# Third-order feature crossing on one core: sixteen shifted tiles of x for layer 1, one layout of h1, stacked tiles for two chunks, ring of four for the split parts

## The chip, the cores and the metric

One core of one Trainium2 chip runs the kernel. The metric is the device time of one launch in microseconds (us), the median of three runs. The engines are TensorE (PE; its weight loads are PEld), VectorE (DVE), ScalarE (ACT), GpSimd (POOL) and SyncE (SP), which here issues the DMAs. Each engine works through its own list of instructions in order and waits on semaphores.

## The reference

For 512 samples with 32 fields and 32 columns each, three layers are computed. `h` is x at first; half of each layer's outputs goes on as `h`, the other half is summed over the columns and returned.

```python
for i, (W, b) in enumerate(zip(Ws, bs)):          # W0: 128 x 1024, W1: 128 x 2048, W2: 1 x 2048
    z = jnp.einsum('bhd,bmd,ohm->bod', h, x, W.reshape(O, H, F))
    z = jax.nn.relu(z + b[None, :, None])
    if i < n_layers - 1:
        h, direct = (z[:, :half, :], z[:, half:, :])
    else:
        direct = z
    directs.append(direct)
return jnp.sum(jnp.concatenate(directs, axis=1), axis=-1)
```

## The kernel before, in words

Samples and columns are flattened to 16384 columns and worked in 32 chunks of 512. Every product of a row of `h` with a row of x becomes one partition of a 128x512 tile, and TensorE contracts the tiles with the weights. Layer 0 needs 4 tiles a chunk plus a small stacked one, layer 1 needs 16.

A **granule** (i, j) is the unit of work: four tiles in one place of the ring `prod` (five places, `RING`). j = 0 is layer 0 for chunk i+1 (accumulated in `acc0`), j = 1 to 4 are the four quarters of layer 1 for chunk i (accumulated in `acc1`). TensorE takes (i,0), a stacked matmul (L333), (i,1) to (i,4), then (i+1,0), and so on. Each end of a granule adds one to `granule_done`; granule n-4 of granule (i,3) is (i-1,4), since a chunk has five.

Of a granule's four tiles some are multiplied whole in f32 (L252, two records each), the others are split: ScalarE copies them rounded (`hi`, L515), GpSimd takes the rest (`lo`, L505), and TensorE needs three fast matmuls (hi by w_hi, hi by w_lo, lo by w_hi; L257, L258, L270). `SPLIT` says how many of j = 0 to 4 go through GpSimd: 3, 2, 3, 2, 3. Of j = 3 one tile more is split by VectorE: its product goes to PSUM (`multiply_d`, L378), ScalarE rounds it (`hi_d`, L520), VectorE subtracts (`make_lo_d`, L385).

VectorE makes the products (`multiply`, L372); before granule n it waits for the end of n-5, whose place it overwrites. Layer 1 needs h1 of the chunk on all partitions in two arrangements: ScalarE writes the first with two operations of 64 partitions (L535) and the second with four of 32 (L540); x comes in eight shifted tiles, four near and four far, and each is used with both arrangements. The stacked tile (16 products, three times over 96 partitions) is made once a chunk (L450, L524, L419).

ScalarE's order in chunk i (from chunk 4 on): hi of (i,0); second arrangement; stacked tile; `leave_direct0`; hi of (i,1) and (i,2); `copy_fields`; hi of (i,3) and `hi_d`; then `leave_hidden1(i-1)` (L556) and `leave_direct1(i-1)` (L561), which empty `acc1` of the chunk before; hi of (i,4); first arrangement of chunk i+1. TensorE must have both of these before it overwrites `acc1`:

```python
elif i:
    pe.wait_ge(h2_ready, i)          # L341, ahead of granule (i,1)
    pe.wait_ge(direct1_ready, i)     # L342
```

SP loads near tiles of chunk i+3 after (i,3) is multiplied and far tiles of chunk i+2 after (i,4). After every even chunk's (i,3), TensorE runs layer 2 of two chunks (L305).

## Time and profile before

| | us |
|---|---|
| median of three runs (lowest, highest) | 525.31 (525.24, 526.82) |
| the profiled execution, whole | 525.03 |
| its span, first to last instruction | 523.1 |
| TensorE busy | 508.2 |
| GpSimd busy | 479.0 |
| VectorE busy | 459.2 |
| ScalarE busy | 446.1 |

The profiled execution has 1.9 us around its span. TensorE's granted clock is 0.999 of full speed. A busy TensorE is read with care: matmuls are pipelined and the end of a record is modelled, so its pace is read from the starts of the records.

### The profile page before, as it was taken

What the parts mean: (1) busy time and instruction counts of PE and PEld (TensorE: products, weight loads), DVE (VectorE), ACT (ScalarE), POOL (GpSimd) and SP (SyncE); (2) the same over time, 40 slices, a digit from 0 to 9 for tenths busy, and PEclk for the clock granted to TensorE, in tenths of its full rate; (3) what the DMA queues carried; (4) which work ended last, traced back from release to release, by engine and by line L of the source; (5) the groups of instructions that cost most, each with busy time, mean ns of one, the idle gap of its engine ahead of it and who ended that gap; (6) DMA issues with size and microseconds to landing.
All of it is one profiled execution on the core that took longest, in us unless ns stands there. A gap on an engine that the chain in (4) does not pass through costs nothing.

```text
span 523.1 us, 5439 instructions
## 1 busy us (share of the span) xinstructions
PE 508.2 (97%) x1890; PEld 346.3 (66%) x1890; DVE 459.2 (88%) x346; ACT 446.1 (85%) x542; POOL 479.0 (92%) x164
## 2 busy tenths in 40 slices
PE   3989999999999999999999999999999999999996
PEld 1356766767667676766767676677666767676674
DVE  4899898989989899998989999999898989999762
ACT  1789989898998989889898998989899898998951
POOL 0399999999999999999999999999999999999991
PEclk9999999999999999999999999999999999999999
DMA  7945555342555424455433455534355542442000
GB/s 268 415 198 202 202 212 200 138 165 111 208 202 210 184 96 158 177 211 202 171 154 107 192 202 211 200 112 159 143 211 202 203 165 91 178 187 91 0 1 20
DMA packets 13850, 88.40 MB, mean 169 GB/s; under 512 B 2176, under 2 KB 4608, under 8 KB 5760
## 3 DMA queue, kind: packets, MB, share of 16 engines
q1 hardware_dynamic: 13824, 88.06, 43.6%
q8 instruction: 15, 0.25, 0.2%
q14 instruction: 11, 0.09, 0.1%
HBM read 87.79 MB, written 0.26 MB: 168 GB/s over the span
## 4 chain that ended last, share of the span: by engine, by line
PE 95%; ACT 1%; DMA 1%; issue 1%; DVE 1%; POOL 0%; SPq 0%; DVEq 0%; ACTq 0%
PE acc L252 31%; PE acc L270 18%; PE acc L257 18%; PE acc L258 18%; PE u L305 3%; PE acc L266 1%; PE acc L263 1%; PE acc L262 1%; PE acc L333 1%; DMA xn<-in_x_near 1%; PE acc L294 1%; ACT h L540 0%; POOL w_lo L499 0%; DVE prod L406 0%; ACT h L535 0%
## 5 line engine op out<-in xcount | busy, mean ns | idle before, releaser
L505 POOL TENSOR_TENSOR lo<-prod,hi 128x1536 fp32r<-128x1536 f32 (+1 forms) x157 | 473.2, 3062 | 12.7 <-ACT hi L515 12.7
L515 ACT ACTIVATE hi<-prod 128x1536 fp32r<-128x1536 f32 (+1 forms) x157 | 202.7, 1309 | 38.1 <-DVE prod L372 35.9
L257 PE MATMUL acc<-hi,w_hi 128*128 128x512 f32 x407 | 222.9, 548 | 0.0
L372 DVE TENSOR_TENSOR prod<-xf,h 128x2048 f32<-128x2048 f32 x64 | 146.3, 2286 | 24.7 <-PE acc L270 22.4
L252 PE MATMUL acc<-prod,w1s 128*128 128x512 f32 x328 | 162.6, 595 | 2.2 <-issue 1.3
L258 PE MATMUL acc<-hi,w_lo 128*128 128x512 f32 x407 | 160.3, 394 | 0.0
L372 DVE TENSOR_TENSOR prod<-xn,h 128x2048 f32<-128x2048 f32 x64 | 129.7, 2026 | 7.1 <-PE acc L270 3.9
L270 PE MATMUL acc<-lo,w_hi 128*128 128x512 f32 x407 | 120.3, 395 | 0.0
L257 PEld LDWEIGHTS acc<-hi,w_hi 128*128 128x128 f32 x407 | 76.7, 189 | 48.3 <-issue 35.5
L258 PEld LDWEIGHTS acc<-hi,w_lo 128*128 128x128 f32 x407 | 76.7, 189 | 48.1 <-issue 37.4
L270 PEld LDWEIGHTS acc<-lo,w_hi 128*128 128x128 f32 x407 | 77.0, 189 | 18.5
L540 ACT ACTIVATE h<-acc,b0s 32x512 f32<-32x512 f32 x124 | 80.0, 645 | 3.1
L252 PEld LDWEIGHTS acc<-prod,w1s 128*128 128x128 f32 x328 | 60.4, 189 | 31.8 <-issue 20.3
L372 DVE TENSOR_TENSOR prod<-xn,fields 128x2048 f32<-128x2048 f32 x30 | 68.5, 2283 | 3.7 <-PE acc L333 3.6
L535 ACT ACTIVATE h<-acc,b0s 64x512 f32<-64x512 f32 x62 | 40.4, 651 | 8.8 <-PE acc L296 7.3
L252 PE MATMUL acc<-prod,w0a 128*128 128x512 f32 x60 | 30.6, 591 | 0.0
L556 ACT ACTIVATE h<-acc,b1s 64x512 f32<-64x512 f32 (+1 forms) x33 | 21.9, 666 | 7.9 <-PE acc L270 7.5
L385 DVE TENSOR_TENSOR lo_d<-prod_d,hi_d 128x512 fp32r<-128x512 f32 x31 | 21.2, 685 | 2.0 <-ACT hi_d L520 1.9
L561 ACT ACTIVATE direct<-acc,b1s 64x512 f32<-64x512 f32 x31 | 21.3, 686 | 0.9 <-DVE sums L424 0.2
L546 ACT ACTIVATE direct<-acc,b0s 64x512 f32<-64x512 f32 x31 | 21.3, 688 | 0.8
L424 DVE TENSOR_REDUCE sums<-direct 128x32 f32<-128x1024 f32 (+2 forms) x18 | 20.9, 1160 | 1.2 <-ACT direct L561 0.7
L419 DVE TENSOR_TENSOR stack<-spare,stack 32x512 fp32r<-32x512 f32 x30 | 20.6, 688 | 0.9
(51 smaller groups left out, 270.4 us busy)
## 6 DMA issues: line engine op xcount, KB each, us to landing
xn<-in_x_near SPq DMA_DIRECT2D x30, 1536.0 KB, 6.4
xf<-in_x_far SPq DMA_DIRECT2D x32, 1024.0 KB, 6.7
xn<-in_x_near SPq DMA_DIRECT2D x4, 512.0 KB, 5.8
xt<-in_x_cols SPq DMA_DIRECT2D x16, 128.0 KB, 6.1
xn<-in_x_near SPq DMA_DIRECT2D x1, 1024.0 KB, 9.5
w1s<-in_w SPq DMA_DIRECT2D x2, 512.0 KB, 10.7
out<-w0b_res SPq DMA_DIRECT2D x1, 258.0 KB, 2.8
w0a<-in_w_straight SPq DMA_DIRECT2D x1, 256.0 KB, 3.8
```

The source lines that it names most:

```text
L252: mm = pe.matmul(acc[:, :], w[t], prod[:, place, t, :], start=closes[0] and t == parts, stop=closes[1] and not parts and t == GROUP - 1)
L257: pe.matmul(acc[:, :], w_hi[t], hi[:, place, t, :], start=False, stop=False)
L258: pe.matmul(acc[:, :], w_lo[t], hi[:, place, t, :], start=False, stop=False)
L270: mm = pe.matmul(acc[:, :], w_hi[t], lo[:, place, t, :], start=False, stop=closes[1] and t == parts - 1)
L372: dve.tensor_tensor(prod[:, n % RING, 0:whole, :], fields[:, 0:whole, :], by.unsqueeze(1).broadcast_to([P, whole, CHUNK]), ALU.mult).then_ ...
L505: pool.tensor_tensor(lo[:, place, some, :], prod[:, place, some, :], hi[:, place, some, :].bitcast(F32), ALU.subtract).then_inc(lo_ready, 1)
L515: act.activation(hi[:, n % RING, some, :], prod[:, n % RING, some, :], ACT.Copy).then_inc(hi_ready, 1)
L535: act.activation(h1[half * HALF:(half + 1) * HALF, 0, :], acc[0:HALF, :], ACT.Relu, bias=b0s[0:HALF, :]).then_inc(h1_ready, 1)
L540: act.activation(h1[q * FIELDS:(q + 1) * FIELDS, 1, :], acc[of, :], ACT.Relu, bias=b0s[of, :]).then_inc(h1_ready, 1)
L546: act.activation(direct[0:HALF, i % 2 * CHUNK:(i % 2 + 1) * CHUNK], u[HALF:P, :] if i == 1 else acc0[HALF:P, :], ACT.Relu, bias=b0s[HALF:P ...
L556: act.activation(h2[i % 2 * HALF:(i % 2 + 1) * HALF, some], acc[0:HALF, some], ACT.Relu, bias=b1s[0:HALF, :]).then_inc(h2_ready, 1)
L561: act.activation(direct[HALF:P, i % 2 * CHUNK:(i % 2 + 1) * CHUNK], acc1[HALF:P, :], ACT.Relu, bias=b1s[HALF:P, :]).then_inc(direct1_ready, 1)
```

## The change

- Layer 1 uses sixteen shifted tiles of x with one arrangement of h1. The x tiles that go with an exchanged order of h1 come ready from DRAM (`x_other`: three loads of four tiles a chunk into `xo`, one place for each j = 2, 3, 4), so L540 goes, and h1 has two buffers by chunk. A chunk's loads are 5 + 12 tiles, before 6 + 4.
- The stacked tile holds two chunks: `x_pair` (96 rows) is loaded once for two chunks, ScalarE copies half of it to PSUM (`copy_pair`, in even chunks, behind hi_d of (i,3)), VectorE multiplies there; TensorE still runs one stacked matmul a chunk, with the weights of its half.
- VectorE splits a tile of j = 1 too (`DVE_GRANULES`).
- `hi` and `lo` have four places (`PART_RING`), and hi of granule n waits for the end of granule n-4.
- The opening loads and splits in another order; (0,1) splits one tile; the last chunk's (31,1) splits two through GpSimd and one through VectorE.

```diff
+PART_RING = 4
-OPENING_SPLIT = ((0, 0, 2, 2, 2), (3, 2, 2, 2, 3))
-CLOSING_SPLIT = (0, 3, 3, 3, 3)
+OPENING_SPLIT = ((0, 1, 2, 2, 2), (3, 2, 2, 2, 3))
+CLOSING_SPLIT = (0, 2, 3, 3, 3)
-DVE_GRANULE = 3
-DVE_TILES = 1
+DVE_GRANULES = (1, 3)
 LEAVE1_AFTER = RING - 2
...
-        hi = sb("hi", [P, RING, MOST, CHUNK], F32R)
+        hi = sb("hi", [P, PART_RING, MOST, CHUNK], F32R)
...
 # SyncE
             for i in range(chunks):
                 if i + XN_RING <= last:
-                    sp.wait_ge(prod_ready, number(i, 3) + 1)
+                    sp.wait_ge(prod_ready, number(i, 1) + 1)
...
                     load_near(i + XN_RING)
-                if i + XF_RING <= last:
-                    sp.wait_ge(prod_ready, number(i, 4) + 1)
-                    load_far(i + XF_RING)
+                for j in range(2, GRANULES):
+                    if i < last:
+                        sp.wait_ge(prod_ready, number(i, j) + 1)
+                        if dve_split(i, j):
+                            sp.wait_ge(prod_d_ready, dve_number(i, j))
+                        load_other(i + 1, j)
+                if i % 2 and (i + 3) // 2 < pairs:
+                    sp.wait_ge(stack_prod_ready, (i + 3) // 2)
+                    load_pair((i + 3) // 2, slice(0, STACKED))
...
 # ScalarE
                 act.wait_ge(prod_ready, n + 1)
-                act.activation(hi[:, n % RING, some, :], prod[:, n % RING, some, :], ACT.Copy).then_inc(hi_ready, 1)
+                if n >= PART_RING:
+
+                    act.wait_ge(granule_done, n - PART_RING + 1)
+                act.activation(hi[:, n % PART_RING, some, :], prod[:, n % RING, some, :], ACT.Copy).then_inc(hi_ready, 1)
...
+            def copy_pair(p):
+
+                act.wait_ge(xp_loaded, 16 * (p + 1))
+                if p > 1:
+                    act.wait_ge(stack_lo_ready, p - 1)
+                act.activation(spare[0:STACKED, :], xp[:, 0, :], ACT.Copy).then_inc(pair_ready, 1)
...
             for i in range(chunks):
-                leave_hidden0(i, 0)
+                leave_hidden0(i)
                 if 0 < i < last:
                     make_hi(i, 0)
-                leave_hidden0(i, 1)
-                if 0 < i < last:
-                    make_stack_hi(i)
-                leave_direct0(i)
...
+                if i % 2 and i < last:
+                    make_stack_hi((i + 1) // 2)
+                if i:
+                    leave_direct0(i)
                 for j in range(1, GRANULES):
                     if j == min(i, LEAVE1_AFTER + 1) and i:
...
                         leave_hidden1(i - 1, acc1)
                         leave_direct1(i - 1)
                     make_hi(i, j)
...
                     if j == 2 and i + 2 <= last:
                         copy_fields(i + 2)
+                    if i % 2 == 0 and i + 2 < last and j == (4 if i == 0 else 3):
+                        copy_pair(i // 2 + 1)
```

On ScalarE, before, an even chunk i from hi of (i,1) to hi of (i,4) stands so (`h` of L556 is h2, the hidden half of layer 1 for the chunk before; `direct` of L561 its direct half):

```order
64 L515 ACTIVATE hi<-prod 128x1024 [waits prod_ready]
65 L515 ACTIVATE hi<-prod 128x1536 [waits prod_ready]
66 L569 ACTIVATE fields<-xn 128x512 [waits xn_loaded0,stack_prod_ready]
67 L515 ACTIVATE hi<-prod 128x1024 [waits prod_ready]
68 L520 ACTIVATE hi_d<-prod_d 128x512 [waits granule_done,prod_d_ready]
69 L556 ACTIVATE h<-acc,b1s 64x512 [waits u_ready,granule_done]
70 L561 ACTIVATE direct<-acc,b1s 64x512 [waits direct_summed]
71 L515 ACTIVATE hi<-prod 128x1536 [waits prod_ready]
```

And in the changed kernel, the same stretch of an even chunk:

```order
87 L554 ACTIVATE hi<-prod 128x1024 [waits granule_done,prod_ready]
88 L559 ACTIVATE hi_d<-prod_d 128x512 [waits granule_done,prod_d_ready]
89 L554 ACTIVATE hi<-prod 128x1536 [waits granule_done,prod_ready]
90 L615 ACTIVATE fields<-xn 128x512 [waits xn_loaded2,prod_ready]
91 L554 ACTIVATE hi<-prod 128x1024 [waits granule_done,prod_ready]
92 L559 ACTIVATE hi_d<-prod_d 128x512 [waits granule_done,prod_d_ready]
93 L566 ACTIVATE spare<-xp 96x512 [waits stack_lo_ready,xp_loaded]
94 L601 ACTIVATE h<-acc,b1s 64x512 [waits u_ready,granule_done]
95 L607 ACTIVATE direct<-acc,b1s 64x512 [waits direct_summed]
96 L554 ACTIVATE hi<-prod 128x1536 [waits granule_done,prod_ready]
```

Every hi has a wait on `granule_done` that it had not, and in even chunks the copy to `spare` stands between hi_d of (i,3) and the two operations that empty `acc1`.

On TensorE, granule (i,1) of a full chunk, behind the stacked matmul, before:

```order
110 L333 MATMUL acc<-stack,w_hi 128x512
111 L252 MATMUL acc<-prod,w1s 128x512 x2
112 L257 MATMUL acc<-hi,w_hi 128x512
113 L258 MATMUL acc<-hi,w_lo 128x512
114 L257 MATMUL acc<-hi,w_hi 128x512
115 L258 MATMUL acc<-hi,w_lo 128x512
116 L270 MATMUL acc<-lo,w_hi 128x512 x2
```

And in the changed kernel:

```order
92 L365 MATMUL acc<-stack,w_hi 128x512 [waits stack_lo_ready]
93 L285 MATMUL acc<-prod,w1s 128x512 [waits prod_ready,direct1_ready,h2_ready]
94 L290 MATMUL acc<-hi,w_hi 128x512 [waits hi_ready]
95 L291 MATMUL acc<-hi,w_lo 128x512
96 L290 MATMUL acc<-hi,w_hi 128x512
97 L291 MATMUL acc<-hi,w_lo 128x512
98 L295 MATMUL acc<-hi_d,w_hi 128x512 [waits hi_d_ready]
99 L296 MATMUL acc<-hi_d,w_lo 128x512
100 L298 MATMUL acc<-lo_d,w_hi 128x512 [waits lo_d_ready]
101 L302 MATMUL acc<-lo,w_hi 128x512 [waits lo_ready]
102 L302 MATMUL acc<-lo,w_hi 128x512
```

One whole tile (L252, now L285) has become three fast matmuls (L295, L296, L298); the wait for `direct1_ready` and `h2_ready` ahead of the granule is the one of L341 and L342.

## Rows read from the trace of the kernel before

**Rows 1.** The page: busy time by engine, and the chain's shares by engine.

```profile
PE 508.2 (97%) x1890; PEld 346.3 (66%) x1890; DVE 459.2 (88%) x346; ACT 446.1 (85%) x542; POOL 479.0 (92%) x164
...
PE 95%; ACT 1%; DMA 1%; issue 1%; DVE 1%; POOL 0%; SPq 0%; DVEq 0%; ACTq 0%
```

**Rows 2.** Timeline of TensorE, first records of granules: start, us, line, operands, count.

```profile
257.38 1.88 PE L252 MATMUL acc<-prod,w1s 128*128 128x512 f32 x4
...
269.34 1.02 PE L252 MATMUL acc<-prod,w0a 128*128 128x512 f32 x2
...
272.52 1.88 PE L252 MATMUL acc<-prod,w1s 128*128 128x512 f32 x4
...
274.47 0.39 PE L258 MATMUL acc<-hi,w_lo 128*128 128x512 f32 x1
...
275.64 1.02 PE L252 MATMUL acc<-prod,w1s 128*128 128x512 f32 x2
...
278.58 1.02 PE L252 MATMUL acc<-prod,w1s 128*128 128x512 f32 x2
...
288.55 1.88 PE L252 MATMUL acc<-prod,w1s 128*128 128x512 f32 x4
```

**Rows 3.** Timeline of ScalarE: hi of (i,3) to leave_direct1, even chunk, odd chunk.

```profile
268.84 1.04 ACT L515 ACTIVATE hi<-prod 128x1024 fp32r<-128x1024 f32 x1
...
271.24 0.69 ACT L561 ACTIVATE direct<-acc,b1s 64x512 f32<-64x512 f32 x1
...
284.95 1.06 ACT L515 ACTIVATE hi<-prod 128x1024 fp32r<-128x1024 f32 x1 [1.33 <-DVE prod L372]
...
287.23 0.69 ACT L561 ACTIVATE direct<-acc,b1s 64x512 f32<-64x512 f32 x1
```

**Rows 4.** Timeline of chunk 4 around the start of its granule (4,1).

```profile
84.25 0.40 PE L333 MATMUL acc<-stack,w_hi 96*128 96x512 f32 x1
84.63 0.68 ACT L561 ACTIVATE direct<-acc,b1s 64x512 f32<-64x512 f32 x1
...
85.38 0.30 PEld L252 LDWEIGHTS acc<-prod,w1s 128*128 128x128 f32 x2 [1.17 <-ACT h L556]
85.41 1.96 PE L252 MATMUL acc<-prod,w1s 128*128 128x512 f32 x4 [0.76 <-ACT h L556]
...
87.43 0.39 PE L258 MATMUL acc<-hi,w_lo 128*128 128x512 f32 x1
```

**Rows 5.** Timeline: ScalarE released by the end of granule (30,4).

```profile
503.59 1.02 PE L252 MATMUL acc<-prod,w1s 128*128 128x512 f32 x2
...
503.79 0.68 ACT L556 ACTIVATE h<-acc,b1s 64x512 f32<-64x512 f32 x1 [1.33 <-PE acc L270]
```

**Rows 6.** Groups by line and shape: busy us, mean ns, idle before.

```profile
L540 ACT ACTIVATE h<-acc,b0s 32x512 f32<-32x512 f32 x124 | 80.0, 645 | 3.1
...
L385 DVE TENSOR_TENSOR lo_d<-prod_d,hi_d 128x512 fp32r<-128x512 f32 x31 | 21.2, 685 | 2.0 <-ACT hi_d L520 1.9
...
L569 ACT ACTIVATE fields<-xn 128x512 f32<-128x512 f32 x30 | 18.1, 603 | 1.0 <-DMA xn<-in_x_near 0.3
```

**Rows 7.** Timeline of GpSimd, the ten low parts of two chunks.

```profile
266.97 30.22 POOL L505 TENSOR_TENSOR lo<-prod,hi 128x1024 fp32r<-128x1024 f32 x10 [0.94 <-ACT hi L515]
```

**Rows 8.** Waits in total, longest last.

```profile
DVE prod L372 <- PE acc L270: 26.3, 52, 1.2
```

**Rows 9.** DMA: GB/s in 40 slices; landing of far tiles; window 20 to 36.

```profile
GB/s 268 415 198 202 202 212 200 138 165 111 208 202 210 184 96 158 177 211 202 171 154 107 192 202 211 200 112 159 143 211 202 203 165 91 178 187 91 0 1 20
...
xf<-in_x_far SPq DMA_DIRECT2D x32, 1024.0 KB, 6.7
...
20.00:36.00 16.00, 14.54 (x43) 7.78 (x43) 15.86 (x10) 13.25 (x18) 14.63 (x6) 1.00 0.79 318
```

**Rows 10.** Opening: near tiles of chunk 2 copied; second stacked matmul.

```profile
23.75 0.60 ACT L569 ACTIVATE fields<-xn 128x512 f32<-128x512 f32 x1 [0.32 <-DMA xn<-in_x_near]
...
53.08 0.40 PE L333 MATMUL acc<-stack,w_hi 96*128 96x512 f32 x1
```

More of the change, by code:

```diff
@@ L130, in cin_kernel @@
         h1 = psum("h1", [P, 2, CHUNK])
-        prod_d = psum("prod_d", [P, DVE_TILES, CHUNK])
-        w0_loaded = [sem(f"w0_loaded{part}") for part in range(2)]
+        prod_d = psum("prod_d", [P, CHUNK])
+        w0_loaded = [sem(f"w0_loaded{part}") for part in range(3)]
         w1_loaded = [sem(f"w1_loaded{half}") for half in range(2)]
@@ L140, in cin_kernel @@
         xn_loaded = [sem(f"xn_loaded{place}") for place in range(XN_RING)]
-        xf_loaded = [sem(f"xf_loaded{place}") for place in range(XF_RING)]
+        xo_loaded = [sem(f"xo_loaded{j}") for j in range(2, GRANULES)]
+        xp_loaded = sem("xp_loaded")
         xt_loaded = [sem(f"xt_loaded{place}") for place in range(2)]
@@ L269, in contract @@
                     for t in range(parts):
-                        mm = pe.matmul(acc[:, :], w_hi[t], lo[:, place, t, :], start=False,
+                        mm = pe.matmul(acc[:, :], w_hi[t], lo[:, part_place, t, :], start=False,
                                        stop=closes[1] and t == parts - 1)
@@ L528, in leave_hidden0 @@
+            def leave_hidden0(i):
                 act.wait_ge(granule_done, number(i - 1, 0) + 1)
                 acc = u if i == 1 else acc0
-                if i:
-                    act.wait_ge(prod_ready, number(i - 1, 4 if which else 2) + 1)
-                if not which:
-                    for half in range(2):
-                        act.activation(h1[half * HALF:(half + 1) * HALF, 0, :], acc[0:HALF, :], ACT.Relu,
-                                       bias=b0s[0:HALF, :]).then_inc(h1_ready, 1)
-                    return
@@ L538, in leave_hidden0 @@
-                for q in range(4):
-                    of = slice((1 - q % 2) * FIELDS, (2 - q % 2) * FIELDS)
-                    act.activation(h1[q * FIELDS:(q + 1) * FIELDS, 1, :], acc[of, :], ACT.Relu,
-                                   bias=b0s[of, :]).then_inc(h1_ready, 1)
+                if i > 1:
+                    act.wait_ge(prod_ready, number(i - 2, 4) + 1)
+                if i > 2:
+                    act.wait_ge(prod_d_ready, dve_number(i - 2, 3))
+                for half in range(2):
+                    act.activation(h1[half * HALF:(half + 1) * HALF, i % 2, :], acc[0:HALF, :], ACT.Relu,
+                                   bias=b0s[0:HALF, :]).then_inc(h1_ready, 1)
@@ L620 @@
     rotated = [(lane + 4 * t + quadrant) % fields for t in range(ROT)]
-    near = np.stack([lane] + rotated[:GROUP] + [(lane + fields // 2) % fields], axis=1)
-    far = np.stack(rotated[GROUP:], axis=1)
+    near = np.stack([lane] + rotated[:GROUP], axis=1)
+    exchanged = [(lane + 4 * t + (quadrant ^ 1)) % fields for t in range(ROT)]
+    tiles = [(exchanged if exchange else rotated)[far * GROUP:(far + 1) * GROUP] for far, exchange in LAYER1]
     x_near = np.ascontiguousarray(chunked[:, near]).reshape(-1, NEAR_TILES * CHUNK)
-    x_far = np.ascontiguousarray(chunked[:, far]).reshape(-1, GROUP * CHUNK)
+    x_other = np.ascontiguousarray(np.stack([chunked[:, np.stack(some, axis=1)] for some in tiles[1:]],
+                                            axis=1)).reshape(-1, GROUP * CHUNK)
+    half = fields // 2
+    both = chunked.reshape(-1, 2, 2, half, CHUNK).transpose(0, 3, 2, 1, 4)
+    both = both.transpose(0, 3, 1, 2, 4).reshape(-1, fields, 2 * CHUNK)
+    x_pair = np.ascontiguousarray(np.tile(both, (1, 3, 1))).reshape(-1, 2 * CHUNK)
     w0 = np.asarray(L0_rec_W0).reshape(P, fields, fields)
@@ L628 @@
     mirrored = np.zeros((P, T0, P), w0.dtype)
-    for s in range(17):
-        m = np.arange(fields if s < 16 else fields // 2)
-        for copy in range(3 if s == 16 else 1):
-            rows = (s % 4 + copy) * fields + m
-            straight[rows, s // 4] = w0[:, m, (m + s) % fields].T
-            if s:
-                mirrored[rows, s // 4] = w0[:, (m + s) % fields, m].T
+    for s in range(16):
+        m = np.arange(fields)
+        rows = s % 4 * fields + m
+        straight[rows, s // 4] = w0[:, m, (m + s) % fields].T
+        if s:
+            mirrored[rows, s // 4] = w0[:, (m + s) % fields, m].T
+    m = np.arange(half)
+    for chunk in range(2):
+        for copy in range(3):
+            rows = copy * fields + chunk * half + m
+            straight[rows, GROUP + chunk] = w0[:, m, m + half].T
+            mirrored[rows, GROUP + chunk] = w0[:, m + half, m].T
     w1_all = np.asarray(L0_rec_W1).reshape(P, HALF, fields)
     w1 = np.zeros((P, T1, P), w1_all.dtype)
-    for j, (which, half) in enumerate(LAYER1):
+    for j in range(len(LAYER1)):
         for t in range(GROUP):
-            h = lane + fields * ((quadrant + which) % 2)
-            w1[:, j * GROUP + t] = w1_all[:, h, rotated[half * GROUP + t]].T
+            w1[:, j * GROUP + t] = w1_all[:, lane + fields * (quadrant % 2), tiles[j][t]].T
     w2 = np.zeros((2, HALF, 2, fields), np.asarray(L0_rec_W2).dtype)
```

221 lines of the change are left out of this document (122 added, 99 removed).

## The prediction

> **What bounds the kernel now.** I read the page first: TensorE is busy 97% of the span and 95% of the chain that ended last [rows 1]. GpSimd is busy 92%, so it is the next limit to watch. Then I read TensorE's timeline over two chunks, by starts. Granule (16,1) begins at 272.52, the same point one pair of chunks earlier and later is 257.38 and 288.55, so a pair takes 31.17 us [rows 2]. The granule with two whole and two split tiles lasts 275.64 - 272.52 = 3.12, the next one, with one whole and three split, 278.58 - 275.64 = 2.94. A whole tile is thus 0.18 dearer than its three fast matmuls, and one fast matmul takes (2.94 - 0.18) / 12 = 0.23. The step from the start of (i,0) to that of (i,1), stacked matmul included, is 272.52 - 269.34 = 3.18. TensorE has no gap there: it is the bound by its own work.
>
> Then I looked for the wait that would come next, and ScalarE's timeline shows it [rows 3]. TensorE may not start (i,1) before `leave_direct1(i-1)` has emptied `acc1`. In even chunk 16 ScalarE starts hi of (16,3) at 268.84, which is 0.50 before TensorE begins (16,0), and ends leave_direct1 at 271.24 + 0.69 = 271.93. TensorE's weight load for (16,1) goes one fast matmul ahead, 0.23 before 272.52, at 272.29. The slack is 0.36 us. Where it was missing the trace shows the price: in chunk 4 leave_direct1 ended at 84.63 + 0.68 = 85.31, the weight load went at 85.38, and the granule that was due at 84.25 + 0.23 = 84.48 began at 85.41 [rows 4]. Its first hi-by-w_lo matmul came 2.02 after its start against 274.47 - 272.52 = 1.95 without a wait. So from the end of leave_direct1 to the effective start it is 0.10 + 0.07 = 0.17 us, and that wait cost 0.93 + 0.07 = 1.0. (The row names L556, but that ended 0.78 earlier; L561 ended just ahead.)
>
> **The change part by part.**
>
> *One more split tile in (i,1).* A whole tile becomes three fast matmuls: 3.12 - 2.94 = 0.18 us less [rows 2]. It happens in (0,1) to (30,1); (31,1) only hands a split from GpSimd to VectorE. From (2,1) to (30,1) that is 29 x 0.18 = 5.2 us less; the first two stand in the opening below.
>
> *hi in a ring of four.* Hi of (i,3) now waits for the end of granule n-4 = (i-1,4), and that is the moment when TensorE begins (i,0). When ScalarE was released by the end of (30,4) it started 503.79 - 503.59 = 0.20 after the next granule began [rows 5]; I take 0.23, bounds 0.20 and 0.30. Before, it started 0.50 ahead of that point. So everything behind it on ScalarE moves 0.7 us later against TensorE: hi_d of (i,3), leave_hidden1(i-1), leave_direct1(i-1), and for the last of these TensorE waits. From the start of hi to the end of leave_direct1 it is 271.93 - 268.84 = 3.09 in the even chunk and 287.23 + 0.69 - 284.95 = 2.97 in the odd one [rows 3]. In odd chunks the wait is then 0.23 + 2.97 + 0.17 - 3.18 = 0.19 us (bounds 0.09 and 0.40).
>
> *copy_pair.* In even chunks 4 to 28 it stands in that same stretch. The nearest operation is the copy of fields, 603 ns for 128x512 [rows 6]; successive starts are a little closer than durations, so I take 0.55 (bounds 0.49 and 0.62). Even chunks wait 0.23 + 3.09 + 0.55 + 0.17 - 3.18 = 0.86 (bounds 0.70 and 1.02).
>
> The order holds from chunk 4 on (earlier chunks empty `acc1` sooner), and chunk 31 does not use `acc1`. Odd chunks 5 to 29: 13 x 0.19 = 2.5. Even chunks 4 to 28: 13 x 0.86 = 11.2. Chunk 30 has no copy: 0.3. Together 14.0 us more (bounds 10.5 and 18.9). The wait of 1.0 in chunk 4 is not paid twice: 1.0 less.
>
> It does not heal itself: the gate is TensorE's own progress, so when TensorE is late the gate is late as well. ScalarE is free when the gate opens: since the gate before it, at (i-1,3), it has one hi of three tiles (1.6 by the 1.06 of two, rows 3) and one copy of fields (0.6), 2.2 us of 2.94.
>
> *Second arrangement of h1 gone.* ScalarE saves four operations of 645 ns a chunk [rows 6], 2.6 us. Nothing of it reaches TensorE, since ScalarE waits at its gates instead; this load is what made it late in chunk 4, which is counted above. If this part did hide a gain, it is the rival "cover holds" below.
>
> *VectorE.* A chunk gains a low part and an own operation for the fourth tile, and loses half of the stacked products and low parts: some 0.15 us a chunk net, an estimate from the 685 ns of a low part [rows 6]. It hides in VectorE's waits for the ring, 26.3 us in total [rows 8]. If that cover were gone it would cost 0.15 x 30 = 4.5 us.
>
> *GpSimd.* The same 13 tiles a chunk: ten low parts in 30.22 us a pair, 0.94 idle ahead of them [rows 7]. The new pair is 31.17 - 2 x 0.18 + 0.19 + 0.86 = 31.86, so it has more room than before. Cost nothing. The Trainium skill (SBUF — State Buffer, "Who interferes with whom") warns that a two-input VectorE operation with both inputs in SBUF blocks GpSimd's reads; the operations added here have one input in PSUM, so by this rule GpSimd is not slowed, and no run of before shows such an operation beside it in the steady stretch.
>
> *DMA.* 17 tiles of 262 KB and half of 393 KB make 4.65 MB a chunk instead of 2.62. At the 415 GB/s of the second slice that is 11.2 us of the 15.9 of a chunk; 318 GB/s were held for 16 us in the window 20 to 36 [rows 9]. A place in `xo` is refilled once it is multiplied and read a chunk later, so a load has about 15.9 - 2.3 = 13.6 us, and far tiles landed in 6.7. SP issues in the order in which they are needed; the small load of pairs goes behind the last. Cost nothing; if it lands late VectorE waits, then ScalarE, and TensorE after its lead of some granules.
> The Trainium skill (DMA: Bandwidth & Descriptors, "Specifications") puts HBM's share of one core near 358 GB/s, and speaks against this change: an estimate by it is 4.65 / 0.358 = 13.0 us a chunk, still below 15.9, and the slice at 415 here was above it. By that page alone I would give the DMA rival twice its chance.
>
> *Opening.* The near tiles of chunk 2 are queued behind 8832 KB, themselves included, not 7296. They landed at about 23.75 [rows 10]; 1.57 MB more at 415 GB/s puts them at 27.5, and ScalarE's copy of them stands ahead of hi of (0,3) and (0,4). From there 0.6 + 1.06, the seven tiles of three low parts at 30.22 / 26 = 1.16 each (8.1) [rows 7] and three fast matmuls (0.7) put the first stacked matmul near 38.0; it was at 37.8. GpSimd then keeps a short lead, and the second, at 53.08 before, comes 0.5 later, the two swaps included. The better order of the first loads might win up to 2 us instead, and late small loads might cost 2.5: bounds -2.0 and +2.5. The end (last chunk, layer 2, output) keeps its order: nothing.
>
> **Sum.** 525.03 for the profiled execution (span 523.1 and 1.9 around it) + 0.5 - 5.2 - 1.0 + 14.0 = 533.3. The median of the runs is 0.28 above the profiled one, so 533.6. Its own range: bounds of the wait and of the opening, taken together less than fully, 529.5 to 539.5.
>
> **The rivals.**
>
> *Cover holds (faster).* ScalarE's release comes early enough that leave_direct1 is never last. Then 525.3 + 0.5 - 5.2 - 1.0 = 519.6. It decides if the stretch from the end of (i-1,4) to the end of leave_direct1 is under 3.0 us in both kinds of chunk. For it: ScalarE has 2.6 us less to do. Against it: the stretch is made of fixed operations behind a fixed gate, and rows 4 show what a late leave_direct1 does. Chance 0.13.
>
> *GpSimd becomes the bound (same).* If its 0.94 idle a pair stays and its 30.22 does too, the pair stays 31.17 and the swap wins nothing: 525.3. For it: 92% busy. Against it: the idle is a wait for hi, and TensorE was not seen waiting for low parts in the steady stretch. Chance 0.04.
>
> *DMA late (much slower).* If the queue held only 268 GB/s, the first slice, a chunk would take 4.65 / 0.268 = 17.4 us, 1.4 over 15.9, in 30 chunks 43 us on top of the forecast: 577. A milder form, single loads late by a few us, gives 540 to 550. Against it: rows 9. Chance 0.05.
>
> *Half of the wait (slower or even).* The odd chunks' 0.19 vanishes and the even ones' falls to 0.4, as when the release is quicker and operations overlap more: 519.6 + 5.2 = 524.8 to 529. Chance 0.06.
>
> **How the numbers follow.** Forecast 0.72. Faster by over 0.3% (below 523.7; about what a measurement of this kernel tells from no change): cover holds, 0.13. Within 0.3%: GpSimd 0.04 and half of the half wait 0.03, 0.07. Slower: 0.72 + 0.05 + 0.03 = 0.80. Range: the forecast's own, stretched down over the half wait and the even case: 525 to 540. It leaves out the faster case and the late DMA.
>
> **What would show it.** In the changed profile TensorE's weight load at the first whole tile of (i,1) (L285) waits for ScalarE, in nearly every chunk from 4 on, about 0.9 us in even and 0.2 in odd chunks beyond the steady step; leave_direct1 (L607) ends just ahead; hi of (i,3) (L554) starts about 0.23 after TensorE begins (i,0), released by TensorE. Pairs of chunks are near 31.9 us apart, granules (i,1) 2.94 long. GpSimd's busy share falls below 92%; VectorE's and ScalarE's waits name TensorE, not DMA. I am wrong if the pair is below 31.2 with no wait ahead of (i,1), or if VectorE waits for `xo`, or if the second stacked matmul comes far from 53.6.

## The result and the profile after

The changed kernel takes **533.88 us** (median; 533.35 to 534.56), the kernel before 525.27 beside it: ratio 1.016, 95% interval 1.0135 to 1.0186. The change makes the kernel 1.6% slower. The profiled execution took 533.35, its span is 531.6, 8.5 longer than before.

The page, answering to [rows 1]: busy time by engine, then the chain's shares.

```profile
PE 510.3 (96%) x1921; PEld 350.8 (66%) x1921; DVE 458.9 (86%) x378; ACT 382.1 (72%) x446; POOL 480.1 (90%) x167
...
PE 88%; DMA 3%; issue 2%; POOL 2%; SPq 2%; DVE 1%; ACT 1%; ACTq 0%; DVEq 0%
```

ScalarE lost 64 us of work, GpSimd's share fell, and TensorE is still the bound. But TensorE's share of the chain fell from 95 to 88%: some of the way to the end is now waiting.

TensorE's timeline over a pair of chunks (start, us, line, operands, count), answering to [rows 2]. L365 is the stacked matmul, the row behind it the start of (i,1); chunk 16 is even, 15 and 17 odd.

```profile
262.62 1.10 PE L285 MATMUL acc<-prod,w1s 128*128 128x512 f32 x2
...
277.43 0.39 PE L365 MATMUL acc<-stack,w_hi 96*128 96x512 f32 x1
278.29 1.10 PE L285 MATMUL acc<-prod,w1s 128*128 128x512 f32 x2 [0.47 <-issue]
...
281.31 1.02 PE L285 MATMUL acc<-prod,w1s 128*128 128x512 f32 x2
...
294.00 0.39 PE L365 MATMUL acc<-stack,w_hi 96*128 96x512 f32 x1
294.23 1.10 PE L285 MATMUL acc<-prod,w1s 128*128 128x512 f32 x2
```

Granule (i,1) should follow its stacked matmul by 0.23. In odd chunks it does (294.23 - 294.00); in the even chunk it follows by 0.86, so 0.63 is waited. The granule itself is 281.31 - 278.29 = 3.02 long, 0.07 over the 2.95 of a granule without a wait, and that 0.07 shows in odd chunks too. The wait is thus 0.70 in even and 0.07 in odd chunks, and a pair takes 294.23 - 262.62 = 31.61, against 31.17 before. The matmul's row prints "issue"; the row of its weight load, just ahead of it, names ScalarE:

```profile
278.25 0.30 PEld L285 LDWEIGHTS acc<-prod,w1s 128*128 128x128 f32 x2 [0.87 <-ACT h L601]
```

Which of ScalarE's two operations came last has to be read from ScalarE's own timeline.

ScalarE, from hi of (i,3) to leave_direct1 (L607), even chunk 16 and odd chunk 17, answering to [rows 3]:

```profile
274.74 1.06 ACT L554 ACTIVATE hi<-prod 128x1024 fp32r<-128x1024 f32 x1 [0.83 <-PE acc L302]
275.70 0.58 ACT L559 ACTIVATE hi_d<-prod_d 128x512 fp32r<-128x512 f32 x1
276.18 0.59 ACT L566 ACTIVATE spare<-xp 96x512 f32<-96x512 f32 x1
276.80 0.68 ACT L601 ACTIVATE h<-acc,b1s 64x512 f32<-64x512 f32 x1
277.50 0.68 ACT L607 ACTIVATE direct<-acc,b1s 64x512 f32<-64x512 f32 x1
...
291.31 1.06 ACT L554 ACTIVATE hi<-prod 128x1024 fp32r<-128x1024 f32 x1 [1.73 <-PE acc L302]
...
293.45 0.69 ACT L607 ACTIVATE direct<-acc,b1s 64x512 f32<-64x512 f32 x1
```

ScalarE had been idle 0.83 and 1.73 us ahead of hi: it is not busy, it is held, and the row says by whom (TensorE's last matmul of (i-1,4), L302). It starts 0.26 after TensorE began (16,0) at 274.48. In the even chunk L601 ends at 276.80 + 0.68 = 277.48 and leave_direct1 (L607) at 277.50 + 0.68 = 278.18; TensorE's granule starts 0.11 after the second. That is the ring of four and `copy_pair`, in one view.

The opening, timeline of TensorE, ScalarE and GpSimd together, answering to [rows 10]:

```profile
28.32 0.60 ACT L615 ACTIVATE fields<-xn 128x512 f32<-128x512 f32 x1 [5.21 <-DMA xn<-in_x_near]
...
29.95 0.50 PE L290 MATMUL acc<-hi,w_hi 128*128 128x512 f32 x1 [1.80 <-ACT hi L554]
29.98 8.15 POOL L541 TENSOR_TENSOR lo<-prod,hi 128x1024 fp32r<-128x1024 f32 x3 [2.65 <-ACT hi L554]
...
32.41 1.22 PE L302 MATMUL acc<-lo,w_hi 128*128 128x512 f32 x2 [1.26 <-POOL lo L541]
...
33.42 3.10 PE L285 MATMUL acc<-prod,w1s 128*128 128x512 f32 x4
...
40.56 4.75 POOL L541 TENSOR_TENSOR lo<-prod,hi 128x1024 fp32r<-128x1024 f32 x2 [2.44 <-ACT hi L554]
40.70 0.40 PE L365 MATMUL acc<-stack,w_hi 96*128 96x512 f32 x1
...
56.84 0.40 PE L365 MATMUL acc<-stack,w_hi 96*128 96x512 f32 x1
```

And the same stretch in windows (busy us and count of PE, PEld, DVE, ACT, POOL; then granted clock, DMA share, GB/s):

```profile
28.00:30.00 2.00, 0.20 (x2) 0.05 (x1) 0.99 (x1) 1.68 (x3) 0.02 (x1) 1.00 1.17 344
...
32.00:34.00 2.00, 1.59 (x3) 1.17 (x4) 1.35 (x2) 1.97 (x4) 2.00 (x2) 0.61 1.02 432
34.00:36.00 2.00, 2.00 (x5) 0.75 (x3) 1.11 (x3) 1.25 (x3) 2.00 (x2) 0.53 1.00 422
```

ScalarE stood 5.21 us at the copy of chunk 2's near tiles, with the hi of two granules queued behind it; TensorE had 0.20 us of work from 28 to 30, waited once more ahead of 32.41, and its granted clock, still 1.00 from 30 to 32, was 0.61 and 0.53 in the two windows from 32 to 36. The four records at 33.42 took 3.17 (to the next hi-by-w_lo matmul at 36.59) where 1.95 is usual [rows 2]. The second stacked matmul comes at 56.84, 3.8 later than before.

**Where the 8.5 us are.** Three marks split the span: the second stacked matmul, the last one (before 490.50, after 499.04), and the end. Up to the second: 56.84 - 53.08 = +3.8. From there to the last: (499.04 - 56.84) - (490.50 - 53.08) = +4.8. Behind it: (531.6 - 499.04) - (523.1 - 490.50) = 0.0.

### The profile page after: what moved, and what is told of

Read it like the earlier page. It is cut to its first block, busy times and chain, and to the rows that moved or that the text cites. A ratio compares the mean times of both kernels' runs of the same rounds, so it can differ in the third digit from the quotient of the medians.

```text
span 531.6 us, 5782 instructions
## 1 busy us (share of the span) xinstructions
PE 510.3 (96%) x1921; PEld 350.8 (66%) x1921; DVE 458.9 (86%) x378; ACT 382.1 (72%) x446; POOL 480.1 (90%) x167
## 4 chain that ended last, share of the span: by engine, by line
PE 88%; DMA 3%; issue 2%; POOL 2%; SPq 2%; DVE 1%; ACT 1%; ACTq 0%; DVEq 0%
PE acc L285 25%; PE acc L302 17%; PE acc L291 17%; PE acc L290 17%; DMA xn<-in_x_near 3%; PE acc L296 3%; PE acc L298 3%; PE acc L295 3%; PE u L337 3%; POOL lo L541 2%; PE acc L365 1%; DVE prod L403 1%; ACT hi L554 1%; SPq L218 0%; SPq L206 0%
## 5 line engine op out<-in xcount | busy, mean ns | idle before, releaser
L541 POOL TENSOR_TENSOR lo<-prod,hi 128x1536 fp32r<-128x1536 f32 (+2 forms) x158 | 473.9, 3052 | 23.7 <-ACT hi L554 23.7
L554 ACT ACTIVATE hi<-prod 128x1536 fp32r<-128x1536 f32 (+2 forms) x158 | 206.2, 1306 | 109.6 <-PE acc L302 87.1
L403 DVE TENSOR_TENSOR prod<-xo,h 128x2048 f32<-128x2048 f32 (+1 forms) x96 | 202.6, 2111 | 26.2 <-PE acc L302 23.0
L285 PE MATMUL acc<-prod,w1s 128*128 128x512 f32 x266 | 139.1, 608 | 6.9 <-issue 6.1
L302 PE MATMUL acc<-lo,w_hi 128*128 128x512 f32 x407 | 120.8, 396 | 1.9 <-POOL lo L541 1.9
L302 PEld LDWEIGHTS acc<-lo,w_hi 128*128 128x128 f32 x407 | 76.7, 189 | 22.0 <-POOL lo L541 3.7
L403 DVE TENSOR_TENSOR prod<-xn,h 128x1536 f32<-128x1536 f32 (+1 forms) x32 | 56.6, 1770 | 15.4 <-PE acc L302 10.1
L285 PEld LDWEIGHTS acc<-prod,w1s 128*128 128x128 f32 x266 | 47.3, 191 | 27.4 <-ACT h L601 11.5
L417 DVE TENSOR_TENSOR lo_d<-prod_d,hi_d 128x512 fp32r<-128x512 f32 x62 | 42.4, 684 | 2.6 <-ACT hi_d L559 2.2
L559 ACT ACTIVATE hi_d<-prod_d 128x512 fp32r<-128x512 f32 x62 | 36.6, 591 | 0.8
L285 PE MATMUL acc<-prod,w0a 128*128 128x512 f32 x60 | 30.6, 592 | 0.0
L601 ACT ACTIVATE h<-acc,b1s 64x512 f32<-64x512 f32 (+1 forms) x33 | 21.9, 666 | 8.9 <-PE acc L302 8.5
L296 PE MATMUL acc<-hi_d,w_lo 128*128 128x512 f32 x62 | 24.8, 400 | 0.0
L298 PE MATMUL acc<-lo_d,w_hi 128*128 128x512 f32 x62 | 24.6, 397 | 0.0
L295 PE MATMUL acc<-hi_d,w_hi 128*128 128x512 f32 x62 | 24.5, 395 | 0.0
```

Of the source, the lines that this page charges most:

```text
L285: mm = pe.matmul(acc[:, :], w[t], prod[:, place, t, :], start=closes[0] and t == parts, stop=closes[1] and not parts and t == GROUP - 1)
L295: pe.matmul(acc[:, :], w_hi[whole], hi_d[:, at, :], start=False, stop=False)
L296: pe.matmul(acc[:, :], w_lo[whole], hi_d[:, at, :], start=False, stop=False)
L298: pe.matmul(acc[:, :], w_hi[whole], lo_d[:, at, :], start=False, stop=False)
L302: mm = pe.matmul(acc[:, :], w_hi[t], lo[:, part_place, t, :], start=False, stop=closes[1] and t == parts - 1)
L403: dve.tensor_tensor(prod[:, n % RING, 0:whole, :], fields[:, 0:whole, :], by.unsqueeze(1).broadcast_to([P, whole, CHUNK]), ALU.mult).then_ ...
```

## The experiments

### Leave layer 1 one granule earlier

```diff
-LEAVE1_AFTER = RING - 2
+LEAVE1_AFTER = PART_RING - 2
```

The operations leave_hidden1 and leave_direct1 now stand ahead of hi of (i,3) and not ahead of hi of (i,4). That is one granule earlier, though two later expectations call it two.

> The two operations that empty acc1 stand ahead of hi of (i,3) instead of behind hi_d and the copy of the pair; nothing else changes. Theory A (they come too late for TensorE, because hi of (i,3) waits for the end of (i-1,4)): the wait ahead of (i,1), 0.71 us in even and 0.08 in odd chunks by the changed kernel's trace, goes: pair of chunks 31.62 to 30.8, time 533.9 - 10.4 = 523.5, between 522.5 and 525. Rival B (the loads, 153 MB instead of 88, slow the steady stretch): no change, 533 to 535. Rival C (a ring of four leaves GpSimd too little lead): hi of (i,3) now comes 1.4 us later, so TensorE waits for low parts and the time rises over 535.

Measured: 523.86 us (520.11 to 524.8), ratio 0.9964 [0.9943, 0.9986]. TensorE and ScalarE around (16,1):

```profile
260.00 1.02 PE L285 MATMUL acc<-prod,w1s 128*128 128x512 f32 x2
...
274.74 0.39 PE L365 MATMUL acc<-stack,w_hi 96*128 96x512 f32 x1
274.97 1.02 PE L285 MATMUL acc<-prod,w1s 128*128 128x512 f32 x2
...
290.84 1.02 PE L285 MATMUL acc<-prod,w1s 128*128 128x512 f32 x2
```
```profile
272.70 0.69 ACT L607 ACTIVATE direct<-acc,b1s 64x512 f32<-64x512 f32 x1
```

leave_direct1 ends at 273.39, 1.6 before (16,1), and the granule follows its stacked matmul by 0.23 again. A pair is 290.84 - 260.00 = 30.84 long, 0.77 shorter than in the changed kernel. One number, the place of two operations in ScalarE's order, takes the whole steady loss back. The two operations wait for the end of (i-1,4) themselves, since they empty `acc1`: here L601 starts at 271.99, 0.20 after TensorE began (16,0) at 271.79. What the edit takes away is what stood between that end and them: hi, hi_d and the copy. These now come behind, which nobody on TensorE feels. This run's opening was worse: its second stacked matmul came at 58.86, 2.0 later than in the changed kernel's profile.

### Only the copy of the pair later

```diff
-                    if i % 2 == 0 and i + 2 < last and j == (4 if i == 0 else 3):
+                    if i % 2 == 0 and i + 2 < last and j == 4:
                         copy_pair(i // 2 + 1)
```

> Only copy_pair moves, in every even chunk behind hi of (i,4), as chunk 0 has it already. Theory A: the even chunks' wait falls by the 0.62 us that the copy takes on ScalarE, to about that of the odd ones, 13 x 0.62 = 8.1 us: 525.8, between 524.8 and 527. Rival B and rival C: within 1 us of 533.9, since neither the loads nor the rings change.

Measured: 528.21 us (527.72 to 529.54), ratio 1.0071 [1.0056, 1.0086], 1.2 above the range expected. TensorE:

```profile
260.94 1.10 PE L285 MATMUL acc<-prod,w1s 128*128 128x512 f32 x2
...
275.75 0.39 PE L365 MATMUL acc<-stack,w_hi 96*128 96x512 f32 x1
276.13 1.10 PE L285 MATMUL acc<-prod,w1s 128*128 128x512 f32 x2
...
292.07 1.10 PE L285 MATMUL acc<-prod,w1s 128*128 128x512 f32 x2
```

The pair is 31.13. The even wait fell from 0.63 + 0.07 to 276.13 - 275.75 - 0.23 = 0.15, and 0.07: by 0.48, not the 0.62 of the copy's step on ScalarE, because hi_d to leave_hidden1 is 0.60 here and was 0.48 in odd chunks. The rest of the miss is the opening, 1.2 later in this run (second stacked matmul 58.06). So behind the gate the copy makes some 0.48 x 13 = 6 us of the wait, and the other operations behind the gate make the rest.

### The kernel before, with hi and lo in a ring of four

```diff
+PART_RING = 4
-        hi = sb("hi", [P, RING, MOST, CHUNK], F32R)
-        lo = sb("lo", [P, RING, MOST, CHUNK], F32R)
+        hi = sb("hi", [P, PART_RING, MOST, CHUNK], F32R)
+        lo = sb("lo", [P, PART_RING, MOST, CHUNK], F32R)
...
+                if n >= PART_RING:
+                    act.wait_ge(granule_done, n - PART_RING + 1)
```

> The kernel before with one edit: hi and lo in four places, hi of granule n waiting for the end of n-4. Theory A: TensorE waits ahead of (i,1) in chunks 4 to 30, without the pair copy 0.08 to 0.2 us each, less the 1.0 us that chunk 4 waited anyway: 526.3 to 530. Rival (the wait of the changed kernel comes from copy_pair alone, the ring costs nothing by itself): 524.5 to 525.8.

Measured: 532.18 us (531.14 to 533.06), ratio 1.0134 [1.0111, 1.0156]. The direction is the theory's, the size is above its range. TensorE and ScalarE:

```profile
275.71 0.40 PE L334 MATMUL acc<-stack,w_hi 96*128 96x512 f32 x1
276.23 1.95 PE L253 MATMUL acc<-prod,w1s 128*128 128x512 f32 x4
...
292.10 0.39 PE L334 MATMUL acc<-stack,w_hi 96*128 96x512 f32 x1
292.47 1.95 PE L253 MATMUL acc<-prod,w1s 128*128 128x512 f32 x4
```
```profile
273.03 1.06 ACT L518 ACTIVATE hi<-prod 128x1024 fp32r<-128x1024 f32 x1 [0.36 <-PE acc L271]
...
275.44 0.68 ACT L564 ACTIVATE direct<-acc,b1s 64x512 f32<-64x512 f32 x1
```

Here the four 645 ns operations of the second arrangement are still in, the copy of the pair is not, and the gate alone delays (i,1) by 0.29 in the even and 0.14 in the odd chunk, with 0.07 behind each: 0.57 a pair. Chunk 4 waits about as long as it did before. From the second stacked matmul to the last this kernel takes 497.77 - 53.58 = 444.2, which is 6.8 more than before, and its opening is 0.5 longer. Nothing else of the change is in this kernel. So the ring of four, which saves room and no time, is enough by itself to make the kernel before slower by 7.2 us in the medians, nearly as much as the whole change does (8.6).

### Thirteen places, no gate in the ring

```diff
-        hi = sb("hi", [P, PART_RING, MOST, CHUNK], F32R)
-        lo = sb("lo", [P, PART_RING, MOST, CHUNK], F32R)
+        hi = sb("hi", [P, PARTS, CHUNK], F32R)
+        lo = sb("lo", [P, PARTS, CHUNK], F32R)
...
-                if n >= PART_RING:
-                    act.wait_ge(granule_done, n - PART_RING + 1)
+                if i == last:
+                    act.wait_ge(granule_done, number(i - 1, j) + 1)
...
-CLOSING_SPLIT = (0, 2, 3, 3, 3)
+CLOSING_SPLIT = (0, 2, 3, 2, 3)
```

PARTS is the sum of SPLIT, 13; j alone fixes a tile's place.

> The changed kernel with the order of ScalarE as it is, but hi and lo in thirteen tile places, as many per j as SPLIT has (3, 2, 3, 2, 3), so that hi of granule n has a place of its own until n-5 is done, and has no wait on granule_done but in the last chunk; the last chunk's (31,3) splits two tiles, not three. Theory A (the gate is what makes leave_direct1 late): hi of (i,3) starts ahead of TensorE's (i,0) again, the wait ahead of (i,1) goes, pair 30.8, 533.9 - 10.4 + 0.2 = 523.7, between 522.5 and 525.5. Rival (the order, with copy_pair in it, is late even without the gate): even chunks keep 0.2 to 0.6 us, 526.5 to 532.

Measured: 524.4 us (522.34 to 526.49), ratio 0.9981 [0.9963, 0.9998]. ScalarE in chunk 16:

```profile
271.16 1.06 ACT L560 ACTIVATE hi<-prod 128x1024 fp32r<-128x1024 f32 x1 [0.30 <-DVE prod L408]
...
273.92 0.68 ACT L613 ACTIVATE direct<-acc,b1s 64x512 f32<-64x512 f32 x1
```

Hi of (16,3) starts 0.86 ahead of TensorE's (16,0) at 272.02, waits for VectorE's product and no longer for TensorE, and leave_direct1 ends at 274.60, 0.60 before (16,1) at 275.20. The pair is 30.84 (starts of (i,1) at 260.23 and 291.07), as with layer 1 left earlier, though `copy_pair` and leave_direct1 stand where the change put them. So the copy costs TensorE nothing without the gate. It is the same cure from the other side: take the gate away and keep the order, or keep the gate and change the order. The opening was late here too (second stacked matmul 58.37).

### A quarter of the far loads

```diff
+                some = GROUP if i == 0 else 1
-                sp.dma_start(xo[:, j - 2, :, :].rearrange("p t c -> p (t c)"),
-                             x_other[rows, :]).then_inc(xo_loaded[j - 2], 16)
+                sp.dma_start(xo[:, j - 2, 0:some, :].rearrange("p t c -> p (t c)"),
+                             x_other[rows, 0:some * CHUNK]).then_inc(xo_loaded[j - 2], 16)
```

> From chunk 1 on the three loads into xo bring one tile of four, so the products of the other tiles use x of chunk 0: the output is not the reference's. Loads fall from 153 to about 81 MB with the same number of DMAs. Theory A: no change in the steady stretch (pair 31.6), 533.0 to 534.5 (the opening's first loads are whole; a little less queue ahead of later ones). Rival B: what the loads cost goes, pair towards 30.8 and time towards 523 to 526.

Measured: 533.28 us (532.32 to 534.26), ratio 1.0157 [1.0138, 1.0176]. TensorE at an even chunk, and the window 262 to 294:

```profile
278.72 0.39 PE L366 MATMUL acc<-stack,w_hi 96*128 96x512 f32 x1
279.57 1.10 PE L286 MATMUL acc<-prod,w1s 128*128 128x512 f32 x2 [0.47 <-issue]
```
```profile
262.00:294.00 32.00, 31.53 (x123) 22.17 (x122) 28.93 (x24) 24.48 (x30) 30.66 (x12) 1.00 0.43 148
```

Half the traffic (148 GB/s; 297 in the changed kernel over the same window), and the same gap of 0.85 to 0.86 ahead of (i,1), the same pair. Twice the traffic costs nothing in the steady stretch.

### The opening: copy chunk 2's near tile later

```diff
-                    if j == 2 and i + 2 <= last:
+                    if j == (4 if i == 0 else 2) and i + 2 <= last:
                         copy_fields(i + 2)
```

> Only in chunk 0: ScalarE copies the fields of chunk 2 behind hi of (0,4), not ahead of hi of (0,3). Theory A for the opening (ScalarE waits 5.2 us for the near tiles of chunk 2 with hi of (0,3) and (0,4) behind it, TensorE idles and its granted clock falls for some us): the first stacked matmul comes 3.0 us earlier, at 37.5 to 38.0 instead of 40.7, with no stretch at a lower granted clock behind 30 us, and the time is 530.5 to 531.5. Rival B (the opening is late because more bytes are loaded in it): the first stacked matmul stays within 0.7 of 40.7, time 533 to 534.5.

Measured: 533.01 us (532.2 to 534.09), ratio 1.0159 [1.0143, 1.0176]: by the ratio no faster than the changed kernel (1.016), and outside what theory A expected. The time and the first stacked matmul, 40.16, both lie where rival B put them. VectorE and TensorE in the opening:

```profile
37.09 2.29 DVE L403 TENSOR_TENSOR prod<-xo,h 128x2048 f32<-128x2048 f32 x1 [1.86 <-issue]
...
40.16 0.50 PE L365 MATMUL acc<-stack,w_hi 96*128 96x512 f32 x1 [1.34 <-DVE stack L448]
```

The idle of TensorE around 29 and the low clock are gone (granted clock 1.00 from 26 to 38), yet the stacked matmul is only 0.5 earlier. TensorE now waits for the stacked operand, which stands on VectorE behind the product of (1,2), and that one starts late. Its far load is queued behind the near tiles of chunk 3. So the low clock was a consequence, and behind it stood the queue of loads, as rival B had it; the last experiment changes that order. In this run the near tiles of chunk 2 landed 1.0 later than in the changed kernel's profile (copied at 29.32 against 28.32), which hides part of the gain: from that copy to the stacked matmul it is 10.84 here and 12.38 there.

### Both edits

```diff
-LEAVE1_AFTER = RING - 2
+LEAVE1_AFTER = PART_RING - 2
...
-                    if j == 2 and i + 2 <= last:
+                    if j == (4 if i == 0 else 2) and i + 2 <= last:
```

> The two moves of e1_leave_early and e4_opening together. Theory A: the steady stretch as in e1_leave_early (pair 30.8, no wait ahead of (i,1)), the opening as in e4_opening, 1.0 us better: 522.4 to 523.2, and hardly ever above 524. If the two are not independent (a shorter lead from the opening makes TensorE wait for low parts later), 523.5 to 525.

Measured: **520.96 us** (520.11 to 521.77), ratio 0.9921 [0.9903, 0.9939]: faster than both kernels, and 1.4 below the range expected. The pair is 30.84, the second stacked matmul came at 55.39. In the profiles that is 3.5 earlier than with layer 1 left earlier alone (58.86), where the expectation counted on 1.0.

### Both edits, without the second tile split by VectorE

```diff
-CLOSING_SPLIT = (0, 2, 3, 3, 3)
+CLOSING_SPLIT = (0, 3, 3, 3, 3)
-DVE_GRANULES = (1, 3)
+DVE_GRANULES = (3,)
```

> As e5_early_and_opening, but VectorE splits a tile of j = 3 only, as before the change; (i,1) has two whole tiles again. What is left of the change is its loads, the single arrangement of h1, the pair stack and the ring of four. Theory A: 30 x 0.18 = 5.4 us more than e5_early_and_opening, 528 to 528.8, pair 31.17 as before the change. Rival (VectorE's extra low part and product cost as much as TensorE saves): within 1.5 us of e5_early_and_opening.

Measured: 527.25 us (525.05 to 528.45), ratio 1.0037 [1.0022, 1.0052], 0.75 below the range expected and far from the rival's. TensorE:

```profile
257.80 1.88 PE L285 MATMUL acc<-prod,w1s 128*128 128x512 f32 x4
...
288.97 1.88 PE L285 MATMUL acc<-prod,w1s 128*128 128x512 f32 x4
```

Without the swap the pair is 31.17, the pair of the kernel before, and 0.33 over the 30.84 with it. So a swap is worth 0.165, not 0.18, and 29 of them 4.8. The medians differ by 6.3; the two profiled spans by 523.3 - 519.5 = 3.8, of which 14 x 0.33 = 4.6 are the pairs and -0.9 the openings (54.49 against 55.39). The rest of the medians' difference is put down to the spread of the opening (below), which is not shown. The pair also says what the other parts of the change are worth in the steady stretch: with the wait gone and without the swap, the far loads, the single arrangement of h1 and the stack of pairs leave it at the 31.17 of the kernel before.

### The order of the loads in the opening

```diff
                 if i + XN_RING <= last:
                     sp.wait_ge(prod_ready, number(i, 1) + 1)
                     if i:
                         sp.wait_ge(prod_d_ready, dve_number(i, 1))
-                    load_near(i + XN_RING)
+                        load_near(i + XN_RING)
                 for j in range(2, GRANULES):
...
                         load_other(i + 1, j)
+                    if i == 0 and j == 2:
+                        load_near(XN_RING)
```

The second variant has `j == GRANULES - 1`, so that the near tiles go behind all three far loads. Both are built on the kernel with both edits, which ran once more beside them.

> The kernel with ScalarE's layer 1 emptied two granules earlier and the copy of chunk 2's field tile after granule 4 of chunk 0, and besides that the near tiles of chunk 3 asked for behind the first far load of chunk 1, not ahead of it. Theory (the opening that is left is set by the order of the bytes queued at some 430 GB/s): the first far load of chunk 1 lands some 3 us earlier, its product starts at about 34.9 us instead of 36.6, the stacked operand of chunk 1 is finished earlier, the first stacked matmul comes at 38.0 to 38.6 us (39.69 without the edit), the second at 53.8 to 54.8 (55.39), the pair of chunks stays at 30.84, and the time is 519.4 to 520.4 us, ratio to before 0.9895 to 0.9915. Rival (GpSimd's low parts or the granted clock hold the opening by themselves): first stacked matmul within 0.6 us of 39.7 and the time 520.6 to 521.8.

> The same, with the near tiles of chunk 3 asked for behind all three far loads of chunk 1. Theory of the queued bytes: the first stacked matmul as in the run with the near tiles behind the first far load (38.0 to 38.6 us), but ScalarE's copy of chunk 3's field tile, which stands after granule 2 of chunk 1 (40.0 us), now waits for the load, some 2 to 4 us, with the high parts of chunk 1 behind it: second stacked matmul 55 to 57, the time 520.5 to 522.5 us. Rival (the loads land early enough for any order): as the other run, within 0.6 us.

> The kernel with both edits (layer 1 emptied two granules earlier, chunk 2's field tile copied after granule 4), once more beside the two runs that change its load order, so that they are compared on the same chip: 520.5 to 521.4 us, first stacked matmul 39.7, second 55.4, pair 30.84.

Measured, on one chip: with both edits 522.37 us (519.94 to 524.92), ratio 0.9946 [0.9927, 0.9965]; near tiles behind the first far load 520.14 (517.25 to 521.47), 0.9899 [0.9877, 0.9921]; behind all three **519.92** (518.12 to 521.47), 0.9901 [0.9879, 0.9923]. By these medians the edit wins 2.2 to 2.5 us. Measured against the earlier batch of the kernel with both edits (0.9921) it would be 1.0 to 1.2, with overlapping intervals; this time that kernel came out above the 520.5 to 521.4 expected. The two orders are the same, as the rival said, but not for its reason: the copy in the second one waited 2.43 us for its load, and no engine behind it passed that on to TensorE (second stacked matmul 53.91, not 55 to 57).

Copy of chunk 2's near tile and first stacked matmul; first the kernel with both edits in this batch, then the near tiles behind the first far load:

```profile
27.82 0.60 ACT L615 ACTIVATE fields<-xn 128x512 f32<-128x512 f32 x1 [1.00 <-DMA xn<-in_x_near]
...
35.45 2.29 DVE L403 TENSOR_TENSOR prod<-xo,h 128x2048 f32<-128x2048 f32 x1 [1.78 <-issue]
...
38.51 0.49 PE L365 MATMUL acc<-stack,w_hi 96*128 96x512 f32 x1 [1.34 <-DVE stack L448]
```
```profile
29.48 0.60 ACT L617 ACTIVATE fields<-xn 128x512 f32<-128x512 f32 x1 [1.37 <-DMA xn<-in_x_near]
...
35.28 2.28 DVE L405 TENSOR_TENSOR prod<-xo,h 128x2048 f32<-128x2048 f32 x1
...
38.80 0.40 PE L367 MATMUL acc<-stack,w_hi 96*128 96x512 f32 x1
```

By the clock time of the stacked matmul this looks like no gain, and 38.80 misses the 38.0 to 38.6 expected. But the near tiles of chunk 2 landed 1.66 later in the second execution, ahead of anything that the edit moves. Counted from the copy it is 38.51 - 27.82 = 10.69 without and 38.80 - 29.48 = 9.32 with the edit: 1.4 us, and VectorE's wait ahead of the far product is gone. In the second variant it is 38.28 - 29.21 = 9.07. What TensorE then still waits for ahead of the stacked matmul is GpSimd: 1.58 us for the low parts of (1,0) in the first variant, 0.86 without the edit. Between executions that copy was seen from 27.82 to 29.87 us in kernels with the same first loads; what moves it is not settled. It would explain the wide ranges: with both edits, this batch had four executions of 12 at a mean granted clock of 0.991 to 0.992, and they took 522.07 to 524.92; with the near tiles behind, all twelve were at 0.996 to 0.999. That those four lost it in the opening is inferred, since only one execution of each is profiled.

## Why the prediction was right, and where it was not

**The forecast's mechanism holds.** The time was to be 533.6, and it is 533.88, slower for the reason given: the ring of four hangs hi of (i,3) on TensorE's own progress, everything behind it on ScalarE comes later, and TensorE waits for leave_direct1 ahead of (i,1). Three runs show it: leave earlier and the wait is gone, take the gate away and it is gone, put the gate alone into the kernel before and the wait is there. That the sum is that close is luck: two of its terms missed with opposite signs, the wait by -3.6 and the opening by +3.3.

- **The swap**: -5.2 was forecast; a swap is worth 0.165 and not 0.18, 29 of them -4.8.
- **The release** of ScalarE by the end of (i-1,4): 0.23 forecast, 0.26 measured.
- **The wait, odd and even chunks, was too large**: 0.19 and 0.86 forecast, 0.07 and 0.70 measured, 13 x 0.77 = 10.0. Over the whole stretch, against 14 pairs of 30.84, it is 10.4 (chunk 28 alone waited 0.28 longer than the other even ones), not 14.0, and just below the term's lower bound. The step that failed is the stretch from the start of hi to the end of leave_direct1, taken over from [rows 3] as 2.97 and 3.09 + 0.55. It was 2.83 and 3.44: hi to hi_d became 0.96 (1.09 and 1.07 before), and hi_d to the next operation 0.48 in both (0.49 and 0.62 before). The copy step was 0.62, at the upper bound. Why hi_d comes sooner was not found. The wait is a small difference of two numbers near 3, so the 0.14 and 0.20 that this stretch was too long are most of the odd chunks' 0.19 and a quarter of the even ones' 0.86.
- **Chunk 4's own wait**: not paid on top of the new one, as forecast. From (2,0) to (4,0) the changed kernel needs 30.85, the pair without a wait.
- **The opening was too small**: +0.5 forecast with bounds of -2.0 and +2.5; measured +3.8, above the upper one; the second stacked matmul at 56.84 and not 53.6 is one of the prediction's own signs of being wrong. The step that failed is the landing of chunk 2's near tiles followed by "0.6 + 1.06, the seven tiles of low parts": only GpSimd's path was costed. The tiles were 0.8 later than 27.5, and GpSimd's three low parts took the 8.15 they should. But TensorE idled meanwhile, soon after ran at the low clock, and was the last one itself: 1.2 in the four whole-tile records and 0.4 in the two matmuls ahead of them (32.41 to 33.42; 0.57 at the full clock, in the run with both edits). TensorE was then late for leave_hidden1 of chunk 0, GpSimd stood 2.44 for the hi behind that, and two later granules waited 0.22 and 0.26 for low parts: 0.8 + 1.6 + 0.5 = 2.9 of the 3.3 missed.
- **The sum** with measured terms: 523.1 + 3.8 - 4.8 + 10.4 - 1.0 = 531.5; the span is 531.6.
- **Second arrangement gone, nothing of it reaches TensorE**: so it is. ScalarE's 64 us less became waits at its gates. Its waits for TensorE's L302 ahead of hi sum to 87.1 us.
- **VectorE at nothing**: holds. Its wait for the ring is still there, and waiting for far tiles is 1.4 us in the whole run:

```profile
L403 DVE TENSOR_TENSOR prod<-xo,h 128x2048 f32<-128x2048 f32 x65 | 148.5, 2284 | 25.5 <-PE acc L302 23.0 <-DMA xo<-in_x_other 1.4 <-issue 0.9
```

- **GpSimd at nothing**: holds. Its ten low parts, answering to [rows 7], take 15.14 + 15.15 = 30.29 us against 30.22, with the added low parts and products of VectorE beside them. The first five:

```profile
264.44 15.14 POOL L541 TENSOR_TENSOR lo<-prod,hi 128x1536 fp32r<-128x1536 f32 x5 [1.16 <-ACT hi L554]
```

The rule of the Trainium skill (SBUF — State Buffer, "Who interferes with whom") that a VectorE operation with one SBUF input leaves GpSimd alone would make this 30.22 again; the trace agrees within 0.07.

- **DMA at nothing**: holds in the steady stretch, shown by the run with a quarter of the far loads; it fails in the opening, where 398 to 432 GB/s, in windows of 2 and 4 us, ran from 12 to 24 and from 30 to 42 us and the order of two loads mattered. The Trainium skill (DMA: Bandwidth & Descriptors, "Specifications") puts HBM's share of a core near 358 GB/s and the fabric's ceiling at 435: by the first, an estimate, the opening's queue would have taken a tenth to a fifth longer than it did (398 / 358 to 432 / 358); what the windows show lies just under the second.
- **The rivals**: "cover holds" fell with the 0.63 ahead of (16,1); its 519.6 is close to the 520.96 of both edits together. "GpSimd the bound" fell with the pair of 30.84. "DMA late" fell with the unchanged pair at half the traffic. "Half of the wait" is nearer than the chance of 0.06 said: the steady part alone, without the opening's miss, would have ended at 525.0 + 0.5 + 4.8 = 530.3, 1.3 above its upper end.
